# Queries and keys in planes of their own in DRAM, and retention work at other tiles

## What was changed

Queries and keys have a plane each in the DRAM buffer, so a row of a stack is 4096 contiguous bytes. A batch item now takes six stores of one part each in place of three stores of two parts each, all from SyncE, in the order queries 0, keys 0, queries 1, loads 0, keys 1, loads 1. VectorE makes both low parts in a row at tile (0, 2). Scores, values, head means, norms and outputs stand at other tiles; ten more matmuls on zeros run at the start; and the second pair of the first normalisation runs ahead of the low parts of the first weights.

```diff
-WARM = 24
+WARM = 34
+QUERY_PARTS = (1, 1, 0)
+KEY_PARTS = (2, 3, 2)
...
     "down": ((0, 6), (0, 7), (0, 9), (0, 11), (0, 13), (0, 15),
-             (1, 8), (1, 9), (1, 11), (1, 12), (1, 13), (1, 15)),
-    "score": ((0, 11), (0, 11), (0, 12), (0, 12), (0, 13), (0, 13), (0, 14), (0, 14),
-              (0, K + 1), (0, K + 1), (1, 4), (1, 4), (1, 9), (1, 9), (1, 11), (1, 11)),
-    "values": ((0, K), (0, K), (1, 12), (1, 12)),
-    "head_mean": ((1, 3), (1, 14)),
-    "output": ((1, 7), (1, 15)),
+             (1, 7), (1, 8), (1, 10), (1, 11), (1, 13), (1, 15)),
+    "score": ((0, 10), (0, 10), (0, 12), (0, 12), (0, 14), (0, 14), (0, 15), (0, 15),
+              (0, K + 1), (0, K + 1), (1, 4), (1, 4), (1, 7), (1, 7), (1, 8), (1, 8)),
+    "values": ((0, K), (0, K), (1, 10), (1, 10)),
+    "head_mean": ((1, 3), (1, 12)),
+    "output": ((1, 8), (1, 15)),
...
-    "mean": ((1, 3), (1, 14)),
-    "norm": ((1, 5), (1, 15)),
+    "mean": ((1, 3), (1, 12)),
+    "norm": ((1, 6), (1, 14)),
...
-    "parts": ((0, 2), (0, 4)),
+    "parts": ((0, 2), (0, 2)),
...
-    "moments": ((0, K + 1), (1, 12)),
+    "moments": ((0, K + 1), (1, 10)),
...
-    "affine": ((1, 3), (1, 14)),
+    "affine": ((1, 3), (1, 12)),
...
-    qk_dram = nc.dram_tensor("query_key_parts", (BC, GH, DH, COPIES, G, 2, T), F32, kind="Internal").ap()
+    qk_dram = nc.dram_tensor("query_key_parts", (BC, 2, GH, DH, COPIES, G, T), F32, kind="Internal").ap()
...
-            def store_parts(b):
+            def store_queries(b):
+                sp.wait_ge(s_parts_hi, 1)
+                sp.wait_ge(s_parts_lo, 1)
+                for c, q in enumerate(QUERY_PARTS):
+                    sp.dma_start(qk_dram[b, 0].rearrange("h d c g n -> (h d) c g n")[:, c],
+                                 parts[:, q, b * T:(b + 1) * T].bitcast(F32)).then_inc(s_parts_stored[b], 16)
+
+            def store_keys(b):
                 sp.wait_ge(s_parts_hi, 2)
                 sp.wait_ge(s_parts_lo, 2)
-                for c, (q, k) in enumerate(((1, 2), (1, 3), (0, 2))):
-                    sp.dma_start(qk_dram[b].rearrange("h d c g a n -> (h d) c g a n")[:, c],
-                                 parts[:, q:k + 1:k - q, b * T:(b + 1) * T].bitcast(F32)).then_inc(s_parts_stored[b], 16)
+                for c, k in enumerate(KEY_PARTS):
+                    sp.dma_start(qk_dram[b, 1].rearrange("h d c g n -> (h d) c g n")[:, c],
+                                 parts[:, k, b * T:(b + 1) * T].bitcast(F32)).then_inc(s_parts_stored[b], 16)
 
             def load_queries_keys(b):
-                sp.wait_ge(s_parts_stored[b], 16 * COPIES)
+                sp.wait_ge(s_parts_stored[b], 2 * 16 * COPIES)
...
-                    sp.dma_start(qblk[HROWS * h:HROWS * (h + 1), h, b].bitcast(F32),
-                                 qk_dram[b, h, :, :, :, 0].rearrange("d c g n -> (d c) g n"))\
+                    sp.dma_start(qblk[HROWS * h:HROWS * (h + 1), h, b].rearrange("p g n -> p (g n)").bitcast(F32),
+                                 qk_dram[b, 0, h].rearrange("d c g n -> (d c) (g n)"))\
                         .then_inc(s_stack[b], 16)
-                sp.dma_start(kstack[:, b].bitcast(F32),
-                             qk_dram[b, :, :, :, :, 1].rearrange("h d c g n -> (h d c) g n"))\
+                sp.dma_start(kstack[:, b].rearrange("p g n -> p (g n)").bitcast(F32),
+                             qk_dram[b, 1].rearrange("h d c g n -> (h d c) (g n)"))\
                     .then_inc(s_stack[b], 16)
...
-            for b in range(BC):
-                store_parts(b)
-                load_queries_keys(b)
+            store_queries(0)
+            store_keys(0)
+            store_queries(1)
+            load_queries_keys(0)
+            store_keys(1)
+            load_queries_keys(1)
...
             def ret_parts_low(m):
...
-                if m == 0:
+                if m == 1:
                     dve.wait_ge(s_tail, 16)
                     for b in range(BC):
-                        dve.tensor_tensor(q1[:, b, :], score[m][:, b * T + P:(b + 1) * T], tail_of("qdecay"), ALU.mult)\
+                        dve.tensor_tensor(q1[:, b, :], score[0][:, b * T + P:(b + 1) * T], tail_of("qdecay"), ALU.mult)\
                             .then_inc(s_q1, 1)
...
             layernorm_apply(zn, 0, 1, range(TB), s_zn)
+            layernorm_apply(zn, 0, 2, range(TB, TI), s_zn)
             weights_low(0)
-            layernorm_apply(zn, 0, 2, range(TB, TI), s_zn)
```

## The computation

```python
xn = _layernorm(x)
q, k, v = (x @ W.T).reshape(b, t, 16, 8)      # for W_q, W_k, W_v, of xn
attn = einsum('bihd,bjhd->bhij', q, k) * decay[None] / scale
y = einsum('bhij,bjhd->bihd', attn, v)
yn = ((y - mean) / sqrt(var + EPS)).reshape(b, t, dm) * gn_weight + gn_bias   # mean over t and d
retention = yn @ W_o.T
# feed-forward: two rounds of
zn = _rmsnorm(z, norm_w); combine = _combine_weights(zn)     # 8 experts, D 128, F 256
h = silu(einsum('td,efd->tef', zn, w1)); y = einsum('tef,edf->ted', h, w2)
z = z + einsum('td,te->td', y, combine)
out = x + retention + z
```

## The kernel as it stood

| what | value |
|---|---|
| time, median of 2 runs | 94.65 us (93.66 to 95.63) |
| the profiled execution: its time | 94.14 us |
| its span, slowest core (core 4) | 92.6 us; the other cores 89.3 to 91.8 |
| TensorE busy / VectorE busy / ScalarE busy | 80.2 / 52.8 / 31.9 us |
| mean granted TensorE clock, core 4 / cores 3 and 5 / the five others | 0.963 / 1.000 / 0.981 |
| packets to DRAM and back and of all loads | 5594, of which 4176 under 2 KB and not under 512 B |
| matmuls of tile (0, 10) begin / those of tile (0, 11) / its `down` ends | 27.54 / 28.32 / 30.95 us |
| first 24 matmuls on zeros end / first transpose starts | 6.57 / 7.53 us |
| mean time of one: store of parts / load of `qblk` / load of `kstack`, issue alone | 0.64 / 0.78 / 0.60 us |

### Profiler output for the unedited kernel

One profiled execution on the slowest core, in us unless ns is written; L12 is line 12 of the kernel. 1 busy time (PEld: TensorE's weight loads), 2 busy tenths in 40 slices (PEclk: granted clock), 3 DMA queues, 4 the chain that ended last, 5 costly groups with the idle time before them and its releaser, 6 DMA issues.

```text
span 92.6 us, 2031 instructions; the slowest of 8 cores (89.3 to 92.6 us)
## 1 busy us (share of the span) xinstructions
PE 80.2 (87%) x596; PEld 68.8 (74%) x596; DVE 52.8 (57%) x183; ACT 31.9 (34%) x67; POOL 15.6 (17%) x38
## 2 busy tenths in 40 slices
PE   2987989999999359995999889997999999993980
PEld 3975864899998247982998669756998987992970
DVE  3979657888414416329388628774169574044371
ACT  3942479891045002202203224846225010253000
POOL 6968000000000000000003303355000000434000
PEclk9999999999999965589999999999999999999999
DMA  0799999105424970371000000000000000000011
GB/s 0 234 233 290 306 326 297 53 11 172 168 62 115 249 254 14 116 177 40 4 0 0 0 7 0 0 0 0 0 7 4 0 0 0 7 4 0 0 57 57
DMA packets 5594, 7.55 MB, mean 82 GB/s; under 512 B 464, under 2 KB 4176, under 8 KB 5456
## 3 DMA queue, kind: packets, MB, share of 16 engines
q1 hardware_dynamic: 5440, 7.34, 27.0%
q10 hardware_dynamic: 144, 0.09, 0.6%
HBM read 5.59 MB, written 1.84 MB: 80 GB/s over the span
## 4 chain that ended last, share of the span: by engine, by line
PE 51%; DMA 12%; issue 9%; DVE 8%; ACT 6%; SPq 5%; POOL 4%; DVEq 1%; POOLq 0%; ACTq 0%
PE down L456 8%; PE down L458 8%; DMA kstack<-query_key_parts 5%; PE up L428 5%; PE score L530 4%; DMA xin<-x 4%; PE up L430 4%; PE up L429 4%; SPq L363 3%; PE yy L543 3%; DVE z_more L780 3%; DMA query_key_parts<-parts 3%; PE score L500 2%; ACT ynT L678 2%; PE up L444 2%
## 5 line engine op out<-in xcount | busy, mean ns | idle before, releaser
L649 ACT ACTIVATE hf<-up 128x512 f32<-128x512 f32 x32 | 18.8, 598 | 37.7 <-PE up L430 34.8
L456 PE MATMUL down<-w2nat,hf 128*128 128x128 f32 x112 | 22.3, 282 | 0.0
L458 PE MATMUL down<-w2nat,hf 128*128 128x128 f32 x112 | 22.1, 280 | 0.0
L456 PEld LDWEIGHTS down<-w2nat,hf 128*128 128x128 f32 x112 | 18.7, 199 | 1.1
L458 PEld LDWEIGHTS down<-w2nat,hf 128*128 128x128 f32 x112 | 17.5, 198 | 0.0
L780 DVE SCALAR_TENSOR_TENSOR total<-down,combine_tok,total 128x128 f32<-128x128 f32 x28 | 8.2, 345 | 10.9 <-PE down L458 10.7
L780 DVE SCALAR_TENSOR_TENSOR z_more<-down,combine_tok,z_more 128x128 f32<-128x128 f32 x28 | 8.0, 346 | 10.9 <-PE down L458 10.9
L428 PE MATMUL up<-zhi,w1hi 128*128 128x512 f32 x28 | 13.2, 471 | 0.2
L902 DVE TENSOR_TENSOR A<-score,decay_sb 128x512 f32<-128x512 f32 x16 | 10.3, 684 | 3.1 <-PE score L530 3.0
L430 PE MATMUL up<-zlo,w1hi 128*128 128x512 f32 x28 | 11.5, 412 | 0.0
L429 PE MATMUL up<-zhi,w1lo 128*128 128x512 f32 x28 | 11.5, 410 | 0.0
(11 more groups left out here) (141 smaller groups left out, 108.3 us busy)
## 6 DMA issues: line engine op xcount, KB each, us to landing
query_key_parts<-parts SPq DMA_DIRECT2D x6, 256.0 KB, 3.5
w1nat<-w SPq DMA_DIRECT2D x4, 256.0 KB, 5.5
w2nat<-w SPq DMA_DIRECT2D x4, 256.0 KB, 7.7
decay_sb<-decay SPq DMA_DIRECT2D x1, 1024.0 KB, 10.5
qblk<-query_key_parts SPq DMA_DIRECT2D x8, 96.0 KB
kstack<-query_key_parts SPq DMA_DIRECT2D x2, 384.0 KB
xin<-x SPq DMA_DIRECT2D x1, 256.0 KB, 3.9
wproj<-w_proj SPq DMA_DIRECT2D x1, 256.0 KB, 5.8
```

Of the source, the lines that this page charges most:

```text
L456: pe.matmul(o[:, toks], hf[:, FC * e, toks], w2nat[:, FC * e, :], start=True, stop=False, skip_group_check=True)
L458: return pe.matmul(o[:, toks], hf[:, FC * e + 1, toks], w2nat[:, FC * e + 1, :], start=False, stop=True, skip_group_check=True)
L649: act.activation(hf[:, k, :], up[n % 2][:, :], ACT.Silu).then_inc(s_h, 1)
```

## Measured

The kernel now needs 3.0% less time.

The changed kernel takes 91.71 us (median of 11 executions) against 94.11 us (median of 10): a ratio of 0.9696, 95% interval 0.9629 to 0.9763, about 2.9 us. The time lies inside the range of the prediction, but the gain is half of the 5.7 us in its sum. The profiled execution took 91.48 us, with a span of 89.9 us on its slowest core, core 5; before it was 94.14 us and 92.6 us on core 4. The five executions of the changed kernel that the ratio counts had slowest spans of 88.9 to 90.3 us.

The account below looks back on a forecast made before the run. The prediction took TensorE to bound the kernel, idle until the stacks land and then at a lower clock. Its terms, -1.5 - 2.5 - 0.9 - 2.0 + 1.2 = -5.7 us, gave 88.9 us, range 86.3 to 92.0 us.

Parts of the forecast that it names:

- The landing of the stacks at 29 to 30 us: Transfers of item 0: sooner low parts and shorter issues and last load, against 1.5 to 2.5 us for more stores.
- 1 us of idle time left, and the lower clock gone on most cores, 4.0 us of the sum: TensorE before the first score: 1.5 us of 2.5 us idle time go, and 2.5 us of lower-clock cost.
- the clock term: TensorE behind the idle time: the lower clock (1.2 GHz) goes on most cores, counted as 2.5 us saved.
- The place of the first scores: The first score stands behind tile (0, 10), at 28.3 us, so about 1 us of idle time stays.
- The wait for `A`, 0.9 us: TensorE's wait for the first `A` tile goes, as scores stand further apart: 0.9 us saved.
- the waits for the norm, 2.0 of 2.3 us: Norm one tile ahead of the output matmul removes most of its two waits: 2.0 of 2.3 us.
- 1.2 us of new waits, of scores for `A` in round 1 and behind ten more matmuls on zeros: Scores wait at tiles (1, 7) and (1, 8), and zero matmuls run past the first transpose: together 1.2 us lost.
- Slower, 97 us, by a landing still at 33 us: Stores hold the landing while scores come 2.6 us sooner; TensorE idles 5 us: 97 us; slower by over 2%, chance 0.03.
- The range: Whole kernel time: 86.3 to 92.0 us around the predicted 88.9 us.

## Afterwards

### Why the prediction was right in direction and gave twice the gain

The main cause of the measured outcome is a balance of three parts. Moving the group norm, and the scores and second experts ahead of it, to earlier tiles of round 1 removed two waits of TensorE, 2.3 us together; with these places alone the kernel took 91.22 us against 93.99 us, a ratio of 0.971. The new transfers alone gave a ratio of 0.969, since the stacks came at most 0.8 us late for scores that stayed at tile (0, 11), and all eight cores kept the full clock there. But the change also moved the first two scores one tile ahead, to where the stacks had not come yet, and that cost about 4.1 us: with the two scores put back to tile (0, 11) alone, the changed kernel had a ratio of 0.926 to the kernel before, not 0.970. That ratio is from executions in which all cores kept the clock.

Point by point:

- **The landing of the stacks at 29 to 30 us: wrong, and the step that failed.** Measured: 31.8 us on the slowest core against 33.1 us before, and on average over the eight cores 31.2 us against 33.1 us. The terms had the right size. The low parts ended 2.6 us sooner (2.5 forecast). From the issue of the first load to that of the last 1.9 us passed instead of 3.4 us, a gain of 1.5 us (1 to 2 forecast, with the landing). Between the low parts and the first load 6.5 us passed instead of 4.3 us, a cost of 2.2 us (1.5 to 2.5 forecast). The middles of the forecast terms give 33.1 - 2.5 - 1.5 + 2.0 = 31.1 us, and even their best ends 30.1 us: the prediction added them wrongly. The last load took 5.38 us to land on the slowest core in place of 4.91 us, on average 4.8 in place of 4.7 us, where it had been thought to shorten. The prediction also counted three stores more ahead of the first load, the queries of the second item; there are six more, nine against three. The queries of the second item were not the main part of the cost: with them behind the loads, the first load was issued only 0.4 us sooner on average, as it waits for the stores of the first item to land.
- **1 us of idle time left, and the lower clock gone on most cores, 4.0 us of the sum: wrong, as it stands on that landing.** The wait was 2.5 to 3.7 us on the eight cores, 0.6 us more on average than before, and the slowest core's mean clock was 0.962 against 0.963. With matmuls on zeros in the wait, the clock stayed at 1.0 and the time fell by about 2.5 us: the clock term had the right size, within an uncertainty of 1 us, on a condition that did not hold. The Trainium skill, "TensorE: Matmul & The Clock Gate", section "HAM oscillation — how this bites in real kernels", tells of the same mechanism, a wait for a DMA after which the matmuls run throttled. The trace of the slowest core agrees: behind an idle time of 3.7 us the clock stood at 0.50, and matmul pieces of 0.23 us took 0.43 us.
- **The place of the first scores: in the sum, but with no price of its own.** The prediction set its landing against the new place, 28.3 us, which is the right way to reckon an idle time. It did not ask what the old place would give: there TensorE asks at 30.95 us, so a landing at 29 to 30 us would have left no wait at all. The landing came 1.4 us sooner and the place 2.6 us sooner, and the wait got longer by 1.1 us between the two slowest cores (3.67 against 2.54 us).
- **The wait for `A`, 0.9 us, and the waits for the norm, 2.0 of 2.3 us: right.** The first went to nothing in the changed kernel and the second went whole.
- **1.2 us of new waits, of scores for `A` in round 1 and behind ten more matmuls on zeros: wrong.** No score of round 1 waits for `A` in the trace. On the two slowest cores the first transposes start 0.6 us later (8.10 against 7.53 us), behind the ten matmuls on zeros, but the matmuls of tile (0, 10) begin at 27.55 us against 27.54 us.
- **Slower, 97 us, by a landing still at 33 us: did not come.** Its mechanism was a real one. On the kernel before, where the stacks do land at about 33 us, moving the first two scores to tile (0, 10) made waits of 3.9 to 4.8 us, and the one execution that can be compared took 96.5 us.
- **The range: held in part by luck.** Of the 5.7 us the 4.0 us of idle time and clock did not come, and neither did the 1.2 us of new waits set against them. The two misses partly cancel, and what is left is the 2.9 us that were measured.

### What to carry to other kernels

A faster transfer is worth only what is left of it at the place of its first reader: when both are moved, write down landing minus arrival once before and once after, and check the sum of the terms against it. Where a wait cannot be removed, put independent matmul work ahead of it and not behind; here two scores one tile later took off another 4.1 us, and matmuls on zeros in the wait 2.5 us. Try the parts of a scheduling change singly: here two parts worth 2.8 and 2.9 us hid a third that took back 4.1 us, and the rest of the change made up the difference.

### What the runs showed of the hardware

- Issues of loads got shorter with contiguous rows of 4096 B: a `qblk` load took a median of 0.42 us of SyncE against 0.78 us, `kstack` 0.40 against 0.60 us, and packets fell from 5594 to 4538. Of these, 4176 before were under 2 KB, the 464 under 512 B among them, and 2736 after. The landing did not get shorter: 4.3 to 5.4 us from the issue of `kstack` over the eight cores, 4.2 to 5.2 us before.
- A store of one part (128 KB) held SyncE for a median of 0.59 us, nearly as long as a store of two parts (256 KB), 0.64 us, so twice as many stores of half the size took almost twice the issue time.
- In the changed kernel the three stores of the first item's keys (keys 0) held SyncE for 2.5 to 3.6 us on all eight cores, where the three of queries 0, of queries 1 and of keys 1 took 1.8 to 1.9 us. On core 5 they took 0.92, 1.40 and 0.59 us. What they waited for is open.
- An idle time of 2.5 to 2.6 us left the clock at 1.0 on cores 0 and 1 of the changed kernel, while behind one of 2.5 us core 4 of the kernel before ran 6.5 us at 0.51. Behind waits for the stacks of 0.8 us and less the clock stayed at 1.0 on every core of the profiled executions, behind waits of 3.9 us and more on none.
